# Fifteen row buffers in an expert loop, and rows asked for ten tiles ahead of the weights in one DMA queue

## The edit

The number of row buffers, XB, goes from 10 to 15. They lie in a tensor that is free in the loop, so that nothing else moves. All fifteen are filled ahead of the loop, and behind the weight copy of tile n the queue then asks for the rows of tile n + 10 instead of n + 5, so that the last ten weight copies, instead of the last five, have no row copy behind them.

```diff
@@ -38,7 +38,7 @@
     U = 5
-    XB, YO = 2 * U, 2 * U
+    XB, YO = 3 * U, 2 * U
     assert TILES % U == 0
@@ -1099,12 +1099,12 @@
                 load_weights(n)
             sp.wait_ge(s["dispatched"], SLOTS // P * 16)
             sp.wait_ge(s2["pads_placed"], E * 16)
-            for n in range(2 * U):
+            for n in range(XB):
                 load_rows(n)
             for n in range(U, TILES):
                 load_weights(n)
-                if n + U < TILES:
-                    load_rows(n + U)
+                if n + 2 * U < TILES:
+                    load_rows(n + 2 * U)
```

## The computation

```python
x = _layernorm(x + _L0_attn_ref(x, ...), axis=-1)
x = _layernorm(x + _L0_ffn_ref(x, ...), axis=-1)

def _L0_ffn_ref(x, Ws1, bs1, Ws2, bs2, We1, be1, We2, be2, Wr, br):   # D=128, E=12, HR=384
    xf = x.reshape(-1, Dm)
    ys = _geglu(xf @ Ws1 + bs1) @ Ws2 + bs2
    logits = (xf @ Wr + br) / TAU
    top_val, top_idx = jax.lax.top_k(logits, 2)
    top_w = jax.nn.softmax(top_val, axis=-1)
    onehot = jax.nn.one_hot(top_idx, E, dtype=x.dtype)
    w = jnp.einsum('nke,nk->ne', onehot, top_w)
    h = jnp.einsum('nd,edh->enh', xf, We1) + be1[:, None, :]
    act = _geglu(h)
    yE = jnp.einsum('enh,ehd->end', act, We2) + be2[:, None, :]
    yr = jnp.einsum('end,ne->nd', yE, w)
    return (ys + yr).reshape(B, T, Dm)
```

## Where the time went without the edit

| what | us |
|---|---|
| time, median of 3 executions (462.14 to 462.6) | 462.2 |
| the profiled execution, its own time | 461.85 |
| its span in the profile | 460.1 |
| TensorE (PE) busy | 395.8 (86%) |
| VectorE (DVE) busy | 313.8 (68%) |
| ScalarE (ACT) busy | 298.7 (65%) |
| GpSimd (POOL) busy | 255.3 (55%) |
| first row copy of the expert loop issued | at 254.18 |
| last weight copy issued | by 416.8 |
| last product of the loop (L1268) starts | at 427.55 |

### Profiler output for the unedited kernel

The page is one execution under the profiler, slowest core; times in us unless marked ns, Lnnn a source line. Parts: engine busy times, 40 slices in busy tenths (PEclk is TensorE's granted clock), DMA queues, the critical chain, the costliest instruction groups (busy, mean ns, idle before and its releaser), DMA issues.

```text
span 460.1 us, 10004 instructions
## 1 busy us (share of the span) xinstructions
PE 395.8 (86%) x2503; PEld 306.1 (67%) x2503; DVE 313.8 (68%) x1065; ACT 298.7 (65%) x715; POOL 255.3 (55%) x328
## 2 busy tenths in 40 slices
PE   0067888998989898999998699999999999999991
PEld 0023556666665674766444699999999899999840
DVE  3669899999998999653864266656554656565162
ACT  2376689988978766685421477776666676766055
POOL 2766666586547877787776044444444444444263
PEclk9997799999999998999999799999999999999996
DMA  5289900000001200111137367666666666664394
GB/s 145 79 184 324 328 6 0 2 0 2 0 2 38 92 32 7 44 44 42 55 105 249 85 222 244 234 236 240 233 235 234 230 237 235 227 233 165 107 340 119
DMA packets 51471, 64.86 MB, mean 141 GB/s; under 512 B 8924, under 2 KB 35292, under 8 KB 51416
## 3 DMA queue, kind: packets, MB, share of 16 engines
q1 hardware_dynamic: 46968, 54.85, 36.1%
q0 software_dynamic: 4448, 9.38, 6.2%
HBM read 21.65 MB, written 13.91 MB: 77 GB/s over the span
## 4 chain that ended last, share of the span: by engine, by line
PE 31%; DVE 19%; SPq 18%; issue 13%; POOL 10%; DMA 4%; ACT 3%; DVEq 0%; ACTq 0%; POOLq 0%
PE bank L1250 9%; POOL dispatched_rows L403 6%; SPq L1095 5%; SPq L1091 5%; PE bank L1268 5%; SPq L1088 4%; PE bank L981 4%; PE bank L963 3%; DVE rec L551 3%; SPq L1083 3%; DVE bst L471 2%; POOL frs L816 2%; PE bank L914 2%; PE bank L915 1%; PE bank L992 1%
## 5 line engine op out<-in xcount | busy, mean ns | idle before, releaser
L1126 POOL DMA_INDIRECT routed_rows<-yo,goes_to x75 | 71.8, 957 | 107.1 <-DVE yo L1166 104.6
L1250 PE MATMUL bank<-xT,w 128*128 128x128 f32 x900 | 117.0, 280 | 2.8 <-issue 1.2
L1250 PEld LDWEIGHTS bank<-xT,w 128*128 128x128 f32 x900 | 109.2, 195 | 5.2 <-issue 3.0
L1158 DVE SCALAR_TENSOR_TENSOR actT<-bank,tile_bias,gl 128x128 f32<-128x128 f32 x225 | 65.3, 345 | 27.2 <-PE bank L1250 18.6
L1203 ACT ACTIVATE gl<-bank,tile_bias 128x128 f32<-128x128 f32 x225 | 66.7, 365 | 22.4 <-PE bank L1250 22.1
L403 POOL DMA_INDIRECT dispatched_rows<-rows_all,slot_i x64 | 63.4, 990 | 18.6 <-issue 17.6
L1268 PE MATMUL bank<-we_sb,actT 128*128 x450 | 63.2, 277 | 1.6 <-DVE yo L1166 0.9
L1268 PEld LDWEIGHTS bank<-we_sb,actT 128*128 128x128 f32 x450 | 56.1, 192 | 3.2 <-issue 3.2
L1166 DVE SCALAR_TENSOR_TENSOR yo<-bank,goes,wb 128x128 f32<-128x128 f32 x75 | 26.2, 350 | 31.3 <-PE bank L1268 26.9
L1197 ACT ACTIVATE xT<-bank 128x128 f32<-128x128 f32 x75 | 20.8, 277 | 35.4 <-PE bank L1242 31.3
L963 PE MATMUL bank<-xk,wfk_sb 128*128 128x512 f32 x64 | 34.6, 657 | 5.9 <-DVE xk L568 5.0
(11 more groups left out here) (201 smaller groups left out, 769.0 us busy)
## 6 DMA issues: line engine op xcount, KB each, us to landing
w<-we_sb SPq DMA_DIRECT2D x75, 384.0 KB
x_all<-dispatched_rows SPq DMA_DIRECT2D x75, 68.0 KB, 2.2
we_sb<-we SPq DMA_DIRECT2D x1, 4608.0 KB
rows_all<-x SPq DMA_DIRECT2D x8, 256.0 KB, 3.0
x_all<-routed_rows SPq DMA_DIRECT2D x8, 256.0 KB, 5.2
rows_all<-routed_rows SPq DMA_DIRECT2D x8, 256.0 KB, 5.3
out<-x_all SPq DMA_DIRECT2D x8, 256.0 KB, 2.5
routed_rows<-yo,goes_to POOLq DMA_INDIRECT x75
```

Source lines behind the costliest of these rows:

```text
L1126: ng.indirect_dma_start(routed, bass.IndirectOffsetOnAxis(ap=goes_to[n // U % DB][:, n % U:n % U + 1], axis=0), yo[n % YO][:, :], None).th ...
L1158: nv.scalar_tensor_tensor(actT[n % UA][:, at], ps_a[j][:, 0:P], tile_bias[:, j, n:n + 1], gl[n % 2][:, at], ALU.add, ALU.mult).then_inc(s2 ...
L1250: return nt.matmul(to[:, 0:P], w1[m][:, off:off + P], xT[m][:, :], start=True, stop=True)
```

## Forecast, written ahead of the run

The sync queue's issue of copies was taken to bound the expert loop. Tile 64 starting 3.6 us late, less 2.1 us of stalls removed, gave +1.5 us: 463.7 us, range 461.2 to 465.8.

## On the chip

New time over old: 1.0085, so slower.

| | before | after |
|---|---|---|
| time, median of 10 executions each, us | 462.14 (460.12 to 463.41) | 465.85 (463.62 to 467.96) |
| ratio of the times, 95% interval | | 1.0085 (1.006 to 1.0111) |
| the profiled execution, its own time | 461.85 | 466.69 |
| its span | 460.1 | 465.0 |
| TensorE busy in the span | 395.8 | 391.6 |

The change makes the kernel slower by 3.7 us, 0.85%.

The account below looks back on a forecast made before the run.

Parts of the forecast that it names:

- the queue, and not TensorE or the bandwidth, paces the loop: From 280 to 416 us the sync queue's issue of two copies a tile sets the pace: 2.29 us against TensorE's 2.12.
- tile 5's weights are asked for 4.3 us later: Ahead of the loop, fifteen row copies take 12.8 us instead of 8.55, so tile 5's weight copy goes out at 267.0.
- the stalls on rows: From tile 64 to 73, VectorE's row waits and the matmuls behind them end: 19.08 us instead of 21.14, 2.06 less.
- from tile 5 to tile 64 the queue needs 134.97 us as before: Each weight copy up to tile 64 still has a row copy behind it, so tile 64's slips equally, 397.70 to 402.0.
- tile 64 starts 2.9 us behind the issue of its own weights: At tile 64, TensorE is held by that tile's weights, estimated landing 2.9 us; start at 404.9, 3.6 us late.
- The way to the other side: Queue spends 0.1 us less per tile's copy pair, 5.9 us over 59 tiles, ending near 459.5; chance of faster 0.20.

## Review

### Why the prediction was wrong

The direction was right and the size was not: +1.5 us forecast, +3.7 us measured, two and a half times as much, and just outside the range that ended at 465.8.

The main cause of the loss is the sync queue's time. Up to tile 64 every weight copy stands behind five row copies more than before, and each of the five holds the queue for 0.85 us. Five such copies added to the old kernel, read by nobody, cost 3.9 us (465.66 against 461.8); the changed kernel with these five issued by GpSimd took 461.71 us, so that none of the loss is left; with five fewer than the old kernel's queue has, the time fell to 458.66 us (461.92 for the old kernel beside it). Moved to tiles 30 to 34 they gave 465.76 us, as much as at the head of the loop. Fifteen buffers with the old order took 462.39 us. The Trainium skill (Trainium Kernel Development and Optimization, Key Constraints) says that issuing from several engines at once "only saves the sequencer's issue time". These runs agree: moving the issue of five copies to GpSimd took the whole loss away.

Point by point:

- That the queue, and not TensorE or the bandwidth, paces the loop: held, by the runs with five copies more and five fewer.
- That tile 5's weights are asked for 4.3 us later: held. It was 4.5 us, 0.3 of it because the row copies began at 254.50 instead of 254.18.
- That the stalls on rows (VectorE waiting for row copies, and TensorE behind it) end and give 2.1 us between tiles 64 and 73: held there, 19.16 us instead of 21.14.
- That from tile 5 to tile 64 the queue needs 134.97 us as before: this step failed, and in the trace it is the larger of the two that did. The queue took 137.34 us (404.59 - 267.25), 2.4 more. Part of that is the chance of one execution, but probably not all. From tile 10's weights to tile 64's, a stretch in which six of the seven kernels issue equally many copies, the three traces with rows ten tiles ahead took 124.72, 125.05 and 125.23 us, the three with rows five ahead 123.15, 123.72 and 124.09; the means are 1.35 us apart. What makes the queue slower is open, as no run isolates it.
- That tile 64 starts 2.9 us behind the issue of its own weights: this step failed too. It started 3.66 us behind (408.25 - 404.59), and not its own weights held it, which had landed a microsecond before, but those of tile 55. They landed 5.16 us after their issue. TensorE gained on the queue again at 2.12 against 2.3 us a tile, and nine tiles did not suffice to catch up. With five head rows on GpSimd it was 4.9 us (402.76 - 397.85), after the 5.07 us of tile 61.

In the trace tile 64 was 6.95 us late and not 3.6; the 3.35 us between are 2.37 of the queue's pace, 0.76 of tile 64's start behind its weights and 0.22 ahead of tile 5. The two traces differ by 1.2 us more than the medians, so not all of it belongs to the change. An estimate for the medians is 1.35 us for the queue and 0.8 for tile 64's start, 2.1 together, and the forecast missed by 2.2.

The 2.9 us were worked out from no row: the rows of the kernel before only bound the term at 3.6. They were close to the middle: the median from issue to landing of the weights of tiles 5 to 64 is 2.70 us in the changed kernel and 2.71 before. But 19 of the 60 took over 3.15 us there, 16 before. Where TensorE waits for rows, it starts a tile's products long after its weights are in (1.57 us in the median of the kernel before), and a weight copy that is a microsecond late costs nothing. Take the row waits away while the queue issues as much, and TensorE runs up against the weights, and each late one holds it: in 15 of the 60 tiles in the changed kernel, in 13 with the head rows on GpSimd, in one in the kernel before. A middle value of a landing was put where the late ones decide. They are not what made the loss, though: with the five unread copies and rows still five tiles ahead TensorE stood at the weights in 2 of 60 tiles, and the kernel took 465.66 us all the same. They and the slower queue are why the row waits, once removed, gave nothing back in the time of the whole kernel (461.71 against 461.8) although the nine tiles from 64 to 73 gained 2 us; in that trace the two took 1.3 us each.

The way to the other side that the prediction named, a queue that becomes faster when rows are asked for far ahead, did not occur; the three traces just compared show it slower. Its price did not fit its own terms either: 5.9 us off the forecast of 463.7 is 457.8 us, and not 459.5.

### What to carry to other kernels

A copy asked for earlier is not free when the queue that issues it is the bound: count what stands ahead of the copy that is needed next, in the order of issue, and price it by the distance of two issues. Prefetch more deeply only in issue slots that are idle, on another engine if need be; otherwise the additional copies are paid for ahead of what is urgent. And before a wait is removed, look at what stands right behind it: a wait that hides the late ones of the next transfer gives back less than its own length.

### What the runs showed of the hardware that was not expected

A wait of TensorE for a weight copy does not bear the copy's name in the profile: it is shown as "issue", in the changed kernel 1.33 us ahead of tile 5 and 2.40 us ahead of tile 55. The queue's row gives only 0.5 us for a weight copy, while its landing is 2.7 us away in the median. The Trainium skill (Perfetto Trace Analysis, DMA Instruction — HWDGE) says that the profiler reports the sequencer's part of such an instruction and not the data movement; the trace agrees.

The time from issue to landing has a common value and stragglers. In all seven kernels the median over tiles 5 to 64 was between 2.67 and 2.74 us, and 14 to 19 of the 60 copies took over 3.15 us, up to 5.16. Neither changed visibly with how far ahead the rows were asked for. A copy has sixteen completion counts; of the 60 copies, 11 to 22 in each trace have fewer than sixteen in the record, so a few landings may be later than given. The first of the sixteen counts comes at 2.5 us in the median and after 3.3 us at the latest; a late copy is late with its last ones. The Trainium skill (DMA: Bandwidth & Descriptors, Why a DMA increments its semaphore by 16 and not by 1) tells of engines that finish independently, each with a count of its own; the trace agrees.

The late copies come with instruction fetches. In each trace the queue q8 carries 16 KB packets, one in about 12 us or five to six tiles of the loop, whose own duration is 0.9 to 1.8 us. Of the 420 weight copies of tiles 5 to 64 in the seven traces, 80 took over 3.5 us. 66 of these 80 had such a packet begin between their issue and their landing, of the other 340 only 46. Tiles with such a packet within 3 us of their issue have medians of 3.2 to 3.7 us, the others 2.7. The page's lines on that queue, of the kernel before:

```profile
q8 instruction: 22, 0.36, 0.3%
q14 instruction: 33, 0.27, 0.2%
```

The Trainium skill (Runtime: NRT & Kernel Launch, Instruction fetch mechanics) says that instruction memory is refilled in blocks of 16 KiB through a DMA queue, the cost of crossing a block's boundary "mostly hidden"; the packets of q8 agree in size (0.36 MB in 22), while those of q14 have 8 KB (0.27 MB in 33). That these packets cause the late landings is inferred from their coincidence; no run removed them.
